# Attention with a mixture of adapters on eight cores: early query tiles lead each group, and half of the first group's inputs are prepared inside its slot

### Which function is being tuned?

```python
# x: (2, 1024, 512); H = 32 heads, G = 8 groups of 4 heads, D = 128
xn = _layernorm(x, axis=-1)
# attention
q = xn @ Wq + bq;  k = xn @ Wk + bk;  v = xn @ Wv + bv      # 4096, 1024, 1024 columns
q, k = _rope(q, pos), _rope(k, pos)
scores = einsum('bgrsd,bgtd->bgrst', qg, k) / sqrt(D)       # causal
ctx = einsum('bgrst,bgtd->bgrsd', softmax(scores), v)
attn = ctx @ Wo + bo
# feed forward
base = xn @ W_base.T + b_base
gate_logits = softmax(xn @ W_gate.T)                        # 8 experts
adapted = gate_logits - sigmoid(xn @ W_thr.T + b_thr) / 8
weights = where(adapted >= 0, adapted, 0), divided by their sum
h = einsum('nd,erd->ner', xn, A)                            # rank 16
ffn = base + einsum('ner,ne,eor->no', h, weights, B) * 2
return x + attn + ffn
```

### Which lines change?

Tiles 0 to 3 and their three chunks now come first in every group, tiles 4 to 7 with seven chunks second. A score of tile 0 waits for the first key half alone, and one of tile 4 for the second. The prologue is gone as a separate list: its work gets steps of its own in a slot "-1", and what has a step over 23 lies in slot 0 (the last two row tiles' turn, the unit K1 and the values of keys 512 to 1023). The row inputs come in five loads instead of four, each table half has its own semaphore, the second query weight has a buffer of its own at the start, and the steps of the inverse root move from VectorE to GpSimd. All tuples of steps have new values, those of the output weights now belong to the group itself, and in the last group the late half closes the work.

```diff
-CHUNKS = ((1, (0,)), (1, (1,)), (1, (2,)), (1, (3,)), (1, (4,)), (1, (5,)), (1, (6, 7)),
-          (0, (0,)), (0, (1,)), (0, (2, 3)))
+CHUNKS = ((0, (0,)), (0, (1,)), (0, (2, 3)),
+          (1, (0,)), (1, (1,)), (1, (2,)), (1, (3,)), (1, (4,)), (1, (5,)), (1, (6, 7)))
 NC = len(CHUNKS)
-LATE = 7
+EARLY = 3
 STEPS = 24
 RING = 3
...
 Q01, K0, Q23, K1 = range(UNITS)
-KINDS = (Q01, K0, K1, Q23)
+KINDS = (Q01, K0, Q23, K1)
 FIRST_KINDS = (Q01, Q23, K0, K1)
 V_UNITS = ST // 2
 HI, LO = 0, 1
...
-SCORE_AT = (0, 1, 4, 6, 8, 8, 11, 13)
-PROJ_AT = (1, 6, 9, 11)
-V_AT = (3, 8)
-TURN_AT = (10, 14, 14, 14, 18, 19, 19, 26, 28, 30)
-ATTEND_AT = (15, 18, 19, 19, 20, 21, 21, 31, 31, 32)
-OUT_AT = (36, 38, 42, 44)
-MAX_AT = (0, 1, 3, 5, 7, 7, 11, 13)
-NORM_AT = (2, 4, 7, 7, 13, 13, 15, 22)
-CROSS_AT = (1, 5, 10, 11)
-V_LOW_AT = (3, 7)
-P_LOW_AT = (10, 13, 14, 17, 18, 18, 18, 26, 27, 29)
-CTX_LOW_AT = (24, 33)
-EXP_AT = (0, 2, 4, 6, 8, 10, 14, 19)
-V_HIGH_AT = (3, 6)
-P_HIGH_AT = (10, 13, 13, 17, 19, 19, 19, 26, 28, 29)
-CTX_HIGH_AT = (23, 32)
-ROT_HIGH_AT = (2, 10, 13, 17)
-WO_HIGH_AT = (0, 0, 11, 15)
-WQ_HIGH_AT = (1, 21)
-WK_HIGH_AT = (14,)
-WV_HIGH_AT = (6,)
-ROTATE_AT = (0, 6, 8, 9)
-ROT_LOW_AT = (1, 8, 13, 17)
-WO_LOW_AT = (0, 8, 12, 14)
-WQ_LOW_AT = (2, 22)
-WK_LOW_AT = (20,)
-WV_LOW_AT = (6,)
-GATE_AT = (4, 4)
-BASE_AT = (6, 15)
+SCORE_AT = (0, 0, 2, 3, 6, 9, 14, 17)
+PROJ_AT = (2, 7, 12, 17)
+V_AT = (6, 16)
+TURN_AT = (13, 14, 16, 19, 22, 23, 25, 26, 30, 30)
+ATTEND_AT = (18, 18, 18, 25, 25, 27, 30, 30, 32, 35)
+OUT_AT = (36, 39, 42, 42)
+MAX_AT = (0, 1, 2, 2, 7, 11, 14, 17)
+NORM_AT = (3, 6, 6, 6, 10, 15, 16, 19)
+CROSS_AT = (2, 10, 14, 17)
+V_LOW_AT = (6, 18)
+P_LOW_AT = (14, 14, 16, 21, 22, 23, 25, 28, 32, 33)
+CTX_LOW_AT = (21, 35)
+EXP_AT = (3, 3, 3, 3, 7, 10, 16, 17)
+V_HIGH_AT = (4, 16)
+P_HIGH_AT = (14, 14, 16, 19, 21, 22, 22, 27, 30, 33)
+CTX_HIGH_AT = (18, 33)
+ROT_HIGH_AT = (9, 12, 15, 20)
+WO_HIGH_AT = (17, 21, 37, 40)
+WQ_HIGH_AT = (6, 14)
+WK_HIGH_AT = (16,)
+WV_HIGH_AT = (16,)
+ROTATE_AT = (0, 6, 8, 18)
+ROT_LOW_AT = (3, 8, 14, 22)
+WO_LOW_AT = (18, 18, 34, 40)
+WQ_LOW_AT = (1, 15)
+WK_LOW_AT = (18,)
+WV_LOW_AT = (16,)
+LOAD_WQ_AT = (3, 12)
+LOAD_WK_AT = (13,)
+LOAD_WV_AT = (21,)
+LOAD_WO_AT = (13, 22, 25, 28)
+X_TURN_AT = (2, 2, 6, 9, 11, 12, 14, 15, 24, 24)
+FIRST_PROJ_AT = (4, 12, 13, 26)
+FIRST_V_AT = (18, 26)
+STATS_AT = (0, 0, 3, 4, 4, 4, 5, 6, 7, 7)
+MOMENTS_AT = (0, 4, 12)
+X_LOW_AT = (0, 0, 8, 8, 8, 8, 16, 19, 22, 22)
+FIRST_CROSS_AT = (7, 13, 13, 24)
+FIRST_V_LOW_AT = (24, 29)
+X_NORM_AT = (1, 2, 4, 7, 8, 9, 14, 15, 19, 19)
+X_HIGH_AT = (3, 3, 7, 9, 10, 11, 18, 18, 22, 22)
+FIRST_HIGH_AT = (0, 3, 3, 9, 14, 26)
+FIRST_ROT_HIGH_AT = (11, 18, 18, 26)
+FIRST_V_HIGH_AT = (20, 26)
+ROOT_AT = (0, 5, 10)
+FIRST_LOW_AT = (2, 5, 6, 15, 19, 22)
+FIRST_ROTATE_AT = (8, 16, 17, 23)
+FIRST_ROT_LOW_AT = (12, 18, 18, 23)
+GATE_AT = (2, 6)
+BASE_AT = (12, 13)
 GTURN_AT = 17
-MOE_AT = (19, 22)
-GATE_COPY_AT = (2, 4)
-GATE_MAX_AT = 4
-GATE_EXP_AT = 6
-GATING_AT = 13
...
-GATED_AT = 14
-LAST_WQ_AT = (6, 19)
-RESIDUAL_AT = 3
-LAST_OUT_AT = (4, 11)
+MOE_AT = (19, 20)
...
+GATING_AT = 11
+GATED_AT = 16
+LAST_WQ_AT = (11, 23)
+RESIDUAL_AT = 22
+LAST_OUT_AT = (40, 45)
...
     found = []
-    for back in (1, 0):
+    for back in (2, 1, 0):
         for k, step in enumerate(at):
             if step == s + back * STEPS:
                 found.append((g - back, k))
     return found
+def first(g, s, at):
+    return [k for i, k in due(g, s, at) if i == -1]
 def of_group(g, s, at):
     return [i * len(at) + k for i, k in due(g, s, at) if 0 <= i < GROUPS]
...
-def wo_at(g, s, at):
-    return [(i - 1) * len(at) + k for i, k in due(g, s, at) if 0 < i < GROUPS]
+def of_heads(g, s, at):
+    return [n for n in of_group(g, s, at) if n < (GROUPS - 1) * RH]
 def fill(g, s):
-    found = [("proj", n) for n in of_next(g, s, PROJ_AT)]
+    found = [("turn", t) for t in first(g, s, X_TURN_AT)]
+    found += [("proj", n) for n in first(g, s, FIRST_PROJ_AT)]
+    found += [("v", n) for n in first(g, s, FIRST_V_AT)]
+    found += [("proj", n) for n in of_next(g, s, PROJ_AT)]
     found += [("v", n) for n in of_next(g, s, V_AT)]
     if g == GROUPS - 1:
...
 def outs(g, s):
-    found = [("out", n) for n in of_group(g, s, OUT_AT) if n < (GROUPS - 1) * RH]
-    for n, at in enumerate(LAST_OUT_AT):
-        if g == GROUPS and s == at:
-            found += [("last", (1 - n) * RH + r) for r in range(RH)]
+    found = [("out", n) for n in of_heads(g, s, OUT_AT)]
+    for i, t in due(g, s, LAST_OUT_AT):
+        if i == GROUPS - 1:
+            found += [("last", t * RH + r) for r in range(RH)]
     return found
 STAGES = (slice(0, QT), slice(QT, QT + TC), slice(QT + TC, XT))
-PROLOGUE = ([("turn", t) for t in range(QT)] + [("proj", 0)]
-            + [("turn", t) for t in range(QT, QT + TC)] + [("proj", 1), ("proj", 2)]
-            + [("turn", t) for t in range(QT + TC, XT)] + [("v", 0), ("proj", 3), ("v", 1)])
+FIRST_WEIGHTS = (("q", 0), ("k", 0), ("q", 1), ("v", 0), ("q", 2), ("k", 1))
 def ring_order():
-    jobs = [u for u in PROLOGUE if u[0] != "turn"]
-    for g in range(GROUPS + 1):
+    jobs = []
+    for g in range(-1, GROUPS + 1):
         for s in range(STEPS):
-            jobs += [u for u in fill(g, s) if u[0] not in ("base", "moe")]
+            jobs += [u for u in fill(g, s) if u[0] not in ("turn", "base", "moe")]
             jobs += [("pt", c) for c in of_group(g, s, TURN_AT)]
     return jobs
...
         def turned(t):
-            return (scores, summed_out)[t % 4 // 2][:, t % 2, :]
+            return (summed_out if t in (2, 3) or t >= 6 else scores)[:, t % 2, :]
...
+        def wq_row(n):
+            return wv_raw[:, :, :].rearrange("p k d -> p (k d)") if n == 1 else wq_raw[:, :]
         def v_part(w):
...
                 else:
-                    sp.wait_ge(x_turned, XT)
+                    sp.wait_ge(x_turned, QT)
...
-            sp.dma_start(x_rows[:, 0:QT, :], rows(xq)).then_inc(x_in[0], 16)
-            sp.dma_start(ident[:, :], masks[:, 2 * P:3 * P]).then_inc(const_in, 16)
-            sp.dma_start(mask, masks[:, 0:2 * P]).then_inc(const_in, 16)
+            def load_x(n):
+                to = (n * 2 + TC) % ST * HID
+                sp.dma_start(prob[:, to:to + 2 * HID].rearrange("p (t n) -> p t n", t=2),
+                             rows(x[n * 2 * P:(n + 1) * 2 * P, :])).then_inc(x_in[n + 1], 16)
+            def load_table(n):
+                sp.dma_start(cos_sin[:, :, n * CH:(n + 1) * CH], tables[:, :, n * CH:(n + 1) * CH])\
+                    .then_inc(table_in[n], 16)
+            sp.dma_start(wo_raw[:, :, :], rows(xq)).then_inc(x_in[0], 16)
+            sp.dma_start(consts, masks[:, P:3 * P]).then_inc(const_in, 16)
             load_wq(0)
-            sp.dma_start(x_rows[:, QT:QT + TC, :], rows(x[0:CH, :])).then_inc(x_in[1], 16)
+            load_x(0)
+            load_x(1)
             load_wk(0)
-            sp.dma_start(x_rows[:, QT + TC:XT - 2, :], rows(x[CH:S - 2 * P, :]))\
-                .then_inc(x_in[2], 16)
-            sp.dma_start(wo_raw[:, :, :], rows(x[S - 2 * P:S, :])).then_inc(x_in[2], 16)
-            sp.wait_ge(const_ok, 2)
             load_wq(1)
+            sp.dma_start(cos_sin_q[:, :, :], qtables).then_inc(qtable_in, 16)
+            sp.dma_start(bias[:, :], bqkv).then_inc(bias_in, 16)
+            load_table(0)
+            load_x(2)
+            load_x(3)
+            load_table(1)
+            sp.dma_start(bthr_wide[:, 0:1], bthr.partition_broadcast(P)).then_inc(bthr_in, 16)
             load_wv(0)
-            sp.dma_start(cos_sin_q[:, :, :], qtables).then_inc(table_in, 16)
-            sp.dma_start(bias[:, :], bqkv).then_inc(table_in, 16)
-            sp.dma_start(cos_sin[:, :, :], tables).then_inc(table_in, 16)
-            sp.dma_start(bthr_wide[:, 0:1], bthr.partition_broadcast(P)).then_inc(table_in, 16)
+            load_wq(2)
+            load_wk(1)
             load_wv(1)
-            load_wo(0)
-            load_wo(1)
-            load_wq(2)
-            load_wq(3)
-            load_wk(1)
-            for g in range(GROUPS):
-                last = g == GROUPS - 1
+            for g in range(GROUPS + 1):
                 for s in range(STEPS):
-                    if s == 0 and g:
-                        load_wq(2 * (g + 1) + 1)
-                        if not last:
-                            load_wk(g + 2)
+                    for n in of_heads(g, s, LOAD_WO_AT):
+                        load_wo(n)
+                    if g == GROUPS:
+                        continue
+                    last = g == GROUPS - 1
+                    if s == LOAD_WQ_AT[0]:
+                        load_wq(2 * g + 3)
+                    if s == LOAD_WQ_AT[1]:
+                        load_wq(LAST_WO if last else 2 * (g + 2))
+                    if s == LOAD_WK_AT[0] and not last:
+                        load_wk(g + 2)
```

(259 more changed lines are left out.)

80 lines of the change are left out of this document (17 added, 63 removed).

### What did one profiled run look like?

One profiled execution on the slowest core, in us unless ns is written; L12 is line 12 of the kernel. 1 busy time (PEld: TensorE's weight loads), 2 busy tenths in 40 slices (PEclk: granted clock), 3 DMA queues, 4 the chain that ended last, 5 costly groups with the idle time before them and its releaser, 6 DMA issues.

```text
span 406.5 us, 5947 instructions; the slowest of 8 cores (401.8 to 406.5 us)
## 1 busy us (share of the span) xinstructions
PE 355.9 (88%) x2176; PEld 309.6 (76%) x2176; DVE 275.2 (68%) x517; ACT 187.3 (46%) x363; POOL 196.9 (48%) x137
## 2 busy tenths in 40 slices
PE   0687598969998999899998999899989998898994
PEld 0566497848796989788887888797968797696883
DVE  2699347675788378956876687757784788438732
ACT  2473323455446445545445543644464555445430
POOL 1545706442619363755257346736292639454220
PEclk9989979989999999999999999999999999989999
DMA  7925202102202211133112220422022101290201
GB/s 212 294 83 156 77 3 77 52 2 77 77 2 59 84 42 52 37 100 98 52 27 52 81 77 2 129 79 77 2 77 79 47 33 52 63 197 7 73 0 53
DMA packets 12269, 28.92 MB, mean 71 GB/s; under 512 B 1488, under 2 KB 1744, under 8 KB 12112
## 3 DMA queue, kind: packets, MB, share of 16 engines
q1 hardware_dynamic: 12240, 28.54, 24.3%
HBM read 28.01 MB, written 0.52 MB: 70 GB/s over the span
## 4 chain that ended last, share of the span: by engine, by line
PE 56%; DVE 28%; POOL 4%; issue 4%; DMA 4%; ACT 3%; SPq 1%; ACTq 0%; DVEq 0%
PE ring L928 21%; PE attended L928 11%; DVE crossed L745 10%; PE scores L928 9%; PE summed_out L928 8%; DVE row_max L759 5%; DVE rot L742 5%; PE ring L1007 4%; DVE prob L767 4%; POOL rot L486 3%; DMA prob<-in_x 2%; DMA wq_raw<-in_wq 1%; DVE probT L773 1%; ACT prob L624 1%; PE scores L995 1%
## 5 line engine op out<-in xcount | busy, mean ns | idle before, releaser
L486 POOL TENSOR_TENSOR rot<-rot,crossed 128x512 f32<-128x512 f32 x30 | 38.7, 1288 | 111.4 <-DVE crossed L745 111.4
L928 PE MATMUL scores<-kT,qT 128*128 128x512 f32 (+3 forms) x288 | 64.5, 354 | 13.6 <-ACT prob L624 9.0
L773 DVE TENSOR_TENSOR probT<-ring,probT 128x512 fp32r<-128x512 f32 (+1 forms) x80 | 49.9, 632 | 35.7 <-ACT probT L556 34.5
L624 ACT ACTIVATE prob<-scores,row_max 128x640 f32<-128x640 f32 (+3 forms) x64 | 47.3, 740 | 57.3 <-DVE row_max L759 57.3
L556 ACT ACTIVATE probT<-ring 128x512 fp32r<-128x512 f32 (+1 forms) x80 | 43.3, 553 | 65.0 <-PE ring L1007 39.7
L759 DVE TENSOR_REDUCE row_max<-scores 128x1 f32<-128x640 f32 (+3 forms) x64 | 48.3, 755 | 28.7 <-PE scores L995 27.9
L928 PEld LDWEIGHTS scores<-kT,qT 128*128 128x128 f32 x288 | 48.7, 192 | 22.1 <-ACT prob L624 11.1
L928 PE MATMUL attended<-probT,v 128*128 128x512 f32 (+3 forms) x288 | 63.3, 355 | 0.0
L928 PE MATMUL ring<-xqT,wq_parts 128*128 128x256 f32 x360 | 50.4, 300 | 3.8 <-DVE xqT L714 2.9
L1007 PE MATMUL ring<-ident,prob 128*128 128x128 f32 x288 | 43.4, 281 | 11.6 <-DVE probT L773 10.2
L928 PEld LDWEIGHTS attended<-probT,v 128*128 128x128 f32 x288 | 47.2, 191 | 6.0 <-DVE probT L773 0.8
(11 more groups left out here) (97 smaller groups left out, 419.1 us busy)
## 6 DMA issues: line engine op xcount, KB each, us to landing
wq_raw<-in_wq SPq DMA_DIRECT2D x16, 512.0 KB, 4.2
wo_raw<-in_wo SPq DMA_DIRECT2D x28, 256.0 KB, 2.8
wk_raw<-in_wk SPq DMA_DIRECT2D x8, 256.0 KB, 4.9
wv_raw<-in_wv SPq DMA_DIRECT2D x4, 512.0 KB, 4.5
prob<-in_x SPq DMA_DIRECT2D x1, 1024.0 KB, 10.1
cos_sin<-in_tables SPq DMA_DIRECT2D x1, 1024.0 KB, 8.5
wq_raw<-in_wbase SPq DMA_DIRECT2D x2, 512.0 KB, 4.3
wq_raw<-in_wo SPq DMA_DIRECT2D x2, 512.0 KB, 5.2
```

What stands on the lines that cost most here:

```text
L486: pool.tensor_tensor(rot[:, u % ROT, :], rot[:, u % ROT, :], crossed_row(u), ALU.add).then_inc(rotated, 1)
L624: act.activation(prob_row(t), score_row(t), ACT.Exp, bias=row_max[:, t:t + 1], accum_out=row_sum[:, t:t + 1]).then_inc(exp_done, 1)
L773: dve.tensor_tensor(probT[:, c % PARTS, LO, 0:n], bank("pt", c)[:, 0:n], probT[:, c % PARTS, HI, 0:n].bitcast(f32), ALU.subtract)\
L928: mm = pe.matmul(to, lhs[a], rhs[b], start=first and n == 0, stop=last and n == 2)
```

### How long did it take before?

| | us |
|---|---|
| median of 3 runs | 409.18 (408.64 to 418.39) |
| the profiled execution, its own time | 408.25 |
| its span on the slowest core | 406.5 (cores 401.8 to 406.5) |
| TensorE matmul busy | 355.9 (88% of the span) |
| TensorE weight load busy (beside the matmuls) | 309.6 (76%) |
| VectorE busy | 275.2 (68%) |
| GpSimd busy | 196.9 (48%) |
| ScalarE busy | 187.3 (46%) |

### What did the forecast say?

The tensor engine was taken to bound the kernel, so only its idle time counts: 409.2 us, less 7.5 at the start, 0 for the middle, plus 1 at the end, gives 402.7; predicted 402 us, between 394 and 409.

### Faster or slower?

Faster: a run takes 5.5% less time than it did.

The changed kernel takes 386.98 us (386.6 to 387.69, 4 runs), the kernel before 410.5 us beside it, a median that counts a run in the chip's slower state (418.39 us), which the ratio leaves out. The ratio is 0.9453, 95% interval 0.9422 to 0.9485: 5.5% faster, about 22 us, three times the forecast 7 us. The profiled execution took 387.32 us, its cores' spans are 380.9 to 384.9 us.

The account below looks back on a forecast made before the run.

Parts of the forecast that it names:

- TensorE bounds the kernel, so only its idle time can be won: Whole kernel: tensor engine busy 38.11 of 40 us mid-kernel, products and sizes unchanged, so only its idle time changes.
- The start, 7.5 us off: Start: the 4.6 us wait goes nearly whole (4) and about half of the 7.3 us (3.5), 7.5 us off.
- The wait of 4.6 us for the second key half's rotation: Start: tensor engine's wait for the last rotated key half, 4.6 us, expected to go nearly whole.
- Half of the 7.3 us of earlier idle time: Idle time between 12 and 42 us: about half, 3.5 us, goes with second inputs prepared beside scores.
- The work that VectorE was to do behind the first score: Start: three rotation steps (1.5 us), low parts of four row tiles (2.4 us), with two value units, behind the first scores.
- The middle, 0: Middle, 125 to 340 us: 6.3 us of waits for probability parts are shuffled by the new order, given 0.
- The end, 1 us worse: End: the late half closes the last group, its seven chunks having less beside them; charged 1 us.
- The way to the other side, eight groups each waiting 1 us more for the long score tiles: All groups: long score tiles come last, each of eight groups waits 1 us more, tail 4 us: 413 us, 1% slower.

### Why the prediction had the direction right and the size wrong

The main cause of the gain is the middle: in slots 1 to 6, with the same matmuls, the kernel takes 247.9 us instead of 258.4, because TensorE's idle time there fell from 12.4 to 2.8 us (9.6 of the 10.5 us). The new steps put work that is ready in front of work that has to wait. The start gives another 6.6 us and the last slot 4.6 us. The forecast was 402 us, between 394 and 409; the kernel takes 387.0. Put into the forecast's sum of 402.7 us, the terms as measured give 402.7 - 10.5 - 5.6 + 0.9 = 387.5: the middle was put at nothing and gave 10.5 us, the end was charged 1 us and gave 4.6, and the start gave 0.9 us less than the 7.5 us forecast.

- **TensorE bounds the kernel, so only its idle time can be won: held, but one term was missing.** The number of matmuls stayed 2,176 and 17.6 of the 22 us are idle time. The other 4.5 us are busy time: before, the granted clock was 0.90 in slot 0 and 0.97 in the last stretch, after it was 0.97 and 1.00 (ahead of slot 0 it was 0.95 and then 0.92, and there were 36 matmuls less). Behind the start, TensorE ran at half speed behind waits of 4.6, 2.6 and 1.8 us in the kernel before, and behind one of 2.5 us alone in the kernel after. So waits that went gave clock back too. The Trainium skill, "TensorE: Matmul & The Clock Gate", "What's actually happening", says that the gate is set by "how busy the PE has been recently"; the trace agrees in that half speed stood behind waits each time. With two output products of the changed kernel put behind the turn that waits for the last scaling, TensorE waited 2.5 or 3.5 us in each of slots 1 to 6, on the slowest core the clock fell to half speed behind each of these waits, and twelve matmuls took 4.58 us instead of 2.95. That run took 417.1 us.
- **The start, 7.5 us off: near in size, but in part by luck, for another reason.** The first score came at 44.0 us instead of 50.6, and slot 0 stayed at 43.0 us, so 6.6 us were won. The wait of 4.6 us for the second key half's rotation is gone, as forecast. Half of the 7.3 us of earlier idle time was to go as well, and did not: these waits were 7.2 us (2.9, 1.9 and 2.4) and are 8.6 us in eight shorter ones. What came instead is work: 36 matmuls (one key unit and one value unit, where the forecast named two value units) moved from before the first score into slot 0. Slot 0 didn't get longer by it, since it ran at a granted clock of 0.97 instead of 0.90: 234 matmuls kept TensorE busy for 37.0 us there, and 214 for 37.2 us before. The work that VectorE was to do behind the first score was also sized wrong: a key half's three rotation steps take 0.75 us each, 2.3 us and not 1.5, and the low parts of two of the four row tiles, not all four, come behind it. With the key unit, the value unit and the last two row tiles prepared ahead of the first score again, the kernel took 395.9 us, 8.9 more. What the split loads and the root's steps on GpSimd gave by themselves was not measured.
- **The middle, 0: this is the step that failed.** The prediction saw 1.9 us of idle time in 40 us and 6.3 us of waits for the probability parts, said that the new order "shuffles it", and counted nothing. It measured 10.5 us. A small idle share was read as a floor, and six repetitions of 1.9 us were not multiplied out. The waits were not inherent to the old order: moving one output product by one step in the old kernel, ahead of the turn that waits for a PSUM bank, took the wait from 1.25 to 0.3 us in each slot and the time from 409.6 to 404.9 us. That accounts for about half of the middle's gain.
- **The end, 1 us worse: wrong sign.** The last stretch fell from 54.6 to 50.0 us although it holds 16 more matmuls. Four waits of the kernel before (1.8, 1.5, 0.5 and 1.6 us) became one of 0.3. The forecast held that the late half's seven chunks would have less beside them. But the last output products of the early half stand ready when the last context is being split; moved ahead of the last value products, they left a wait of 1.56 us open again, and the last stretch took 51.2 us. That is 1.2 of the 4.6 us. With one gate product of the old order moved into the 1.8 us wait, 1.3 us of it came back at the next score and the kernel took 412.0 us beside 408.6, so what the other waits of the old tail hang on stays open.
- **The way to the other side, eight groups each waiting 1 us more for the long score tiles: did not happen.** In slots 1 to 6 no wait of the scores for the exponential is left, where there were six of 0.65 us. The tail, charged 4 us in that case, got 4.6 us shorter.

Whether the early tiles had to lead for the middle's gain stays open. Half of it was had in the old tile order by one number, the step of that output product. A second number, a value product four steps earlier, made that kernel 424.9 us instead of faster, since the product then waited 1.95 us for its own parts. And the new tile order alone secures nothing: with two products one step later it takes 417.1 us and is slower than the kernel before, at 409.6. What is shown is that the place of single pieces decides much, in either order; the tile order and the steps of all other pieces changed together, and no run takes them apart.

### What carries over to other kernels?

Where the bounding engine waits a little in a part that repeats, multiply the wait by the repetitions before calling it a floor: 1.9 us in a slot of 43 made 11.5 of the 12.4 us of idle time in six slots, and 9.6 us could be won. Look at what stands directly behind each wait in the engine's own queue; if it is ready earlier and needs none of the scarce buffers, it belongs in front. Then look whether what is moved is truly ready there, for a piece moved too early waits itself, in every slot.

### What did the runs show of the hardware?

A wait of TensorE can cost more than its length. Waits of 0.65 and 1.27 us in each slot of the kernel before left the granted clock at 1.00 from 160 to 200 us. Waits of 2.5 or 3.5 us in each of slots 1 to 6 of the run with two delayed products brought it to half speed, 1.2 of 2.4 GHz, for a while in each of these slots on the slowest core and in four to six of them on every core, and twelve matmuls behind one of them took 1.6 us longer. In all that run had 20.9 us more of PE's waits on VectorE's scaling and parts (26.2 instead of 5.3 us), and 8.1 us more of busy time by its page (11.8 us on the slowest cores).

Between these lengths the same wait cost clock on one core and not on another. All eight cores of the kernel before have the wait of 1.83 us in the last slot; behind it the clock fell to half speed on core 3 and stayed at 1.00 on core 2. All eight cores of the changed kernel have the wait of 2.50 us at the end of slot 0; the clock fell behind it on five of them and stayed at 1.00 on cores 0, 1 and 7. In the old order with two numbers changed, the value product waits 1.95 us in each of slots 1 to 6, and each core fell to half speed in one of the six slots alone. So the clock's share in a time can't be read from the length of one wait.
